# Rope queries and keys projected with head dimensions on partitions, halves exchanged by transfers; score banks from two to three, projection banks from two to one

### What is the reference?

```python
# x: 8 x 512 x 128, layer-normed; wqkv 128 x 3072; 16 heads of 64
qkv = jnp.einsum('bsh,hf->bsf', x, wqkv).reshape(b, s, 3, H, D)
q, k, v = (qkv[:, :, 0], qkv[:, :, 1], qkv[:, :, 2])
q, k = rope_alternate(q, pos), rope_alternate(k, pos)
q = q / jnp.sqrt(jnp.float32(D))
logits = jnp.einsum('bqhd,bkhd->bhqk', q, k)
probs = jax.nn.softmax(logits + causal, axis=-1)
ctx = jnp.einsum('bhqk,bkhd->bqhd', probs, v).reshape(b, s, H * D)
return jnp.einsum('bsf,fh->bsh', ctx, wo)

def rope_alternate(inputs, position):          # 32 angles per position
    first, second = jnp.split(inputs, 2, axis=-1)
    return jnp.concatenate([first * cos - second * sin, second * cos + first * sin], axis=-1)
```

### What does the change do?

- Queries and keys: the weights are the stationary operand and x^T the moving one, so a projection gives 128 head dimensions (two heads) x 512 positions, already laid out as qT and kT. An item is now one pair of heads, not one tile of positions; the number of items and of their matmuls stays. The transposes of rotated tiles are gone.
- ScalarE copies the projection from its bank into `straight`. Four transfers from the queue of SyncE, 32 partitions x 512 each, write it to `crossed` with the halves of each head exchanged.
- VectorE multiplies `straight` by cosines, GpSimd multiplies `crossed` by signed sines one place later, VectorE adds the two into qT or kT two places later.
- The scale of queries goes into the weights once, in the stage before.
- Scores get three banks, projections one.

```diff
-    rope = np.stack([np.concatenate([cos, cos], 1), np.concatenate([-sin, sin], 1)], 1)
+    which = np.arange(P) % half
+    sign = np.where(np.arange(P) % DH < half, np.float32(-1), np.float32(1))
+    rope = np.stack([cos.T[which], sin.T[which] * sign[:, None]], 1)
...
-        rope_sb = keep("rope_sb", [P, TILES, 2, DH])
+        rope_sb = keep("rope_sb", [P, 2, N])
...
                             if (it, s) in CAST_AT:
                                 c = CAST_AT[it, s]
                                 act.wait_ge(s_w2, 16 * (c + 1))
+                                if c == 0:
+                                    nc.scalar.activation(chunk, chunk, ACT.Copy, scale=DH ** -0.5).then_inc(s_scaled, 1)
+                                    act.wait_ge(s_scaled, 1)
...
-            byc = sb("r_byc", [P, 2, 512])
-            bys = sb("r_bys", [P, 2, 512])
-            turned = sb("r_turned", [P, 2, 512])
+            straight = sb("r_straight", [P, 2, N])
+            crossed = sb("r_crossed", [P, 2, N])
+            by_cos = sb("r_by_cos", [P, 3, N])
...
-            PROJ = [(w, t) for t in range(TILES) for w in "qk"] + [("v", t) for t in range(TILES)]
-            NQK = 2 * TILES
+            PROJ = [(w, i) for i in range(HQ) for w in "qk"] + [("v", t) for t in range(TILES)]
+            NQK = 2 * HQ
...
-            RT_LAG = 2
-
-            sring = Ring(sem, "rope_scores", 2, [(p, n, e) for p in range(HP) for n in range(NS) for e in range(2)])
+            MUL_LAG, ADD_LAG = 1, 2
+            CROSSINGS = P // half
+
+            sring = Ring(sem, "rope_scores", 3, [(p, n, e) for p in range(HP) for n in range(NS) for e in range(2)])
             pring = Ring(sem, "rope_probT", 2, [(p, n) for p in range(HP) for n in range(5)])
-            qring = Ring(sem, "rope_proj", 2, [(b, *key) for b in range(B) for key in
-                                               [("x",)] + [key for u in range(2) for n in range(len(PROJ)) for key in
-                                                           [("q", u, n)] + [("t", u, n - RT_LAG)] * (0 <= n - RT_LAG < NQK)]])
+            qring = Ring(sem, "rope_proj", 1, [(b, *key) for b in range(B) for key in
+                                               [("x",)] + [("q", u, n) for u in range(2) for n in range(len(PROJ))]])
             cring = Ring(sem, "rope_ctx", 1, list(range(HP)) + ["out"])
...
-            SB, QB, PB, CB = bank[0:2], [bank[2], bank[6]], bank[4:6], bank[7:8]
+            SB, QB, PB, CB = [bank[i] for i in (0,1,6,)], [bank[i] for i in (2,)], bank[4:6], bank[7:8]
...
-            def turns(b, u, k):
-
-                return b * NQK + (u * (NQK // 2) + k // 2)
+            def item(b, u, k):
+
+                return (2 * b + u) * NQK + k
...
-                        c = ("qkv".index(w) * 2 + u) * 512
-                        for m, (a, w2) in enumerate(SPLIT):
-                            ins = nc.tensor.matmul(QB[qring.slot((b, "q", u, n))][:, :], xnT_r[a][:, t * P:(t + 1) * P],
-                                                   wqkv2[w2][:, c:c + 512], start=(m == 0), stop=(m == len(SPLIT) - 1))
+                        dst = QB[qring.slot((b, "q", u, n))]
+                        for m, (hl, xl) in enumerate(SPLIT):
+                            if w == "v":
+                                c = 2 * INNER + u * 512
+                                ins = nc.tensor.matmul(dst[:, :], xnT_r[xl][:, t * P:(t + 1) * P], wqkv2[hl][:, c:c + 512],
+                                                       start=(m == 0), stop=(m == len(SPLIT) - 1))
+                            else:
+                                c = "qk".index(w) * INNER + (u * HQ + t) * P
+                                ins = nc.tensor.matmul(dst[:, :], wqkv2[hl][:, c:c + P], xnT_r[xl][:, :],
+                                                       start=(m == 0), stop=(m == len(SPLIT) - 1))
                         qring.fill(ins, (b, "q", u, n))
-                        k = n - RT_LAG
-                        if 0 <= k < NQK:
-                            pe.wait_ge(s_turn[k % 2], turns(b, u, k) + 2)
-                            qring.wait_empty(pe, (b, "t", u, k), 0)
-                            for m in range(4):
-                                ins = nc.tensor.transpose(QB[qring.slot((b, "t", u, k))][:, m * P:(m + 1) * P], turned[:, k % 2, m * P:(m + 1) * P],
-                                                          ident[:, :])
-                            qring.fill(ins, (b, "t", u, k))
 
                     def scores(b, p, n):
+                        if n == 0:
+                            pe.wait_ge(s_rot, item(b, p // HQ, 2 * (p % HQ) + 2))
...
-                        if p < HP and p % HQ == 0:
-                            qring.wait_freed(pe, (b, "t", p // HQ, NQK - 1), 0)
...
-                        k = n - RT_LAG
-                        if not 0 <= k < NQK:
                             return
-                        w, t = PROJ[k]
-                        qring.wait_full(act, (b, "t", u, k), 0)
-                        src = QB[qring.slot((b, "t", u, k))][:, :].rearrange("p (m q) -> p m q", q=P)
-                        p0 = u * HQ
-                        if w == "q":
-                            ins = nc.scalar.activation(qT[:, p0:p0 + HQ, t * P:(t + 1) * P], src, ACT.Copy, scale=DH ** -0.5)
-                        else:
-                            ins = nc.scalar.activation(kT[:, p0:p0 + HQ, t * P:(t + 1) * P], src, ACT.Copy)
-                        qring.free(ins, (b, "t", u, k))
+                        g = item(b, u, n)
+                        qring.wait_full(act, (b, "q", u, n), 0)
+                        if g >= 2:
+                            act.wait_ge(s_cos, g - 1)
+                            act.wait_ge(s_sin, g - 1)
+                        ins = nc.scalar.activation(straight[:, g % 2, :], QB[qring.slot((b, "q", u, n))][:, :], ACT.Copy)
+                        qring.free(ins, (b, "q", u, n))
...
-                    def add(b, u, k):
-                        qring.wait_freed(pool, (b, "q", u, k), 0)
-                        if k >= 2:
-                            qring.wait_full(pool, (b, "t", u, k - 2), 0)
-                        nc.gpsimd.tensor_tensor(turned[:, k % 2, :], byc[:, k % 2, :], bys[:, k % 2, :], ALU.add)\
-                            .then_inc(s_turn[k % 2], 1)
+                    def by_sin(b, u, n):
+                        k = n - MUL_LAG
+                        if not 0 <= k < NQK:
+                            return
+                        g = item(b, u, k)
+                        pool.wait_ge(s_crossed[g % 2], 16 * CROSSINGS * (g // 2 + 1))
+                        nc.gpsimd.tensor_tensor(crossed[:, g % 2, :], crossed[:, g % 2, :], rope_sb[:, 1, :], ALU.mult)\
+                            .then_inc(s_sin, 1)
 
                     def begin():
-                        for k in range(NQK):
-                            add(0, 0, k)
+                        for n in range(len(PROJ)):
+                            by_sin(0, 0, n)
...
-                    def rotate(b, u, k):
-                        if k >= NQK:
-                            return
-                        w, t = PROJ[k]
-                        qring.wait_full(dve, (b, "q", u, k), 0)
-                        dve.wait_ge(s_turn[k % 2], turns(b, u, k) + 1)
-                        qk = QB[qring.slot((b, "q", u, k))]
-                        hd = 512 // DH
-                        nc.vector.tensor_tensor(byc[:, k % 2, :].rearrange("p (h d) -> p h d", d=DH),
-                                                qk[:, :].rearrange("p (h d) -> p h d", d=DH),
-                                                over(rope_sb[:, t, 0, :], hd), ALU.mult)
-                        ins = nc.vector.tensor_tensor(
-                            bys[:, k % 2, :].rearrange("p (h s d) -> p h s d", s=2, d=half),
-                            qk[:, :].rearrange("p (h s d) -> p h s d", s=2, d=half)[:, :, ::-1, :],
-                            rope_sb[:, t, 1, :].rearrange("p (s d) -> p s d", s=2).unsqueeze(1)
-                            .broadcast_to([P, hd, 2, half]), ALU.mult)
-                        qring.free(ins, (b, "q", u, k))
+                    def rotate(b, u, n):
+                        k = n - ADD_LAG
+                        if 0 <= k < NQK:
+                            g = item(b, u, k)
+                            w, i = PROJ[k]
+                            dve.wait_ge(s_cos, g + 1)
+                            dve.wait_ge(s_sin, g + 1)
+                            nc.vector.tensor_tensor((qT if w == "q" else kT)[:, u * HQ + i, :], by_cos[:, g % 3, :],
+                                                    crossed[:, g % 2, :], ALU.add).then_inc(s_rot, 1)
+                        if n < NQK:
+                            g = item(b, u, n)
+                            qring.wait_freed(dve, (b, "q", u, n), 0)
+                            if g >= 3:
```

(81 more changed lines are left out.)

### What did one profiled run look like?

How to read it: one execution, slowest core, us unless ns; L and a number is a source line. 1 busy time by engine, 2 the same in 40 slices (tenths; PEclk the granted TensorE clock), 3 DMA queues, 4 the chain that set the end, 5 groups by cost and what they waited for, 6 DMA issues and landing times.

```text
span 1637.0 us, 27914 instructions
## 1 busy us (share of the span) xinstructions
PE 1408.4 (86%) x10650; PEld 1099.9 (67%) x10650; DVE 945.2 (58%) x2411; ACT 723.2 (44%) x1863; POOL 550.7 (34%) x797
## 2 busy tenths in 40 slices
PE   5998989889998987889999789899889898889864
PEld 4686869677785874666767567667567666667542
DVE  3635555464545555676565766666666666665523
ACT  3334142423324113656455564554555564565421
POOL 1212112020202114455454454454454454553310
PEclk8999989999999998999999999999999999999975
DMA  5510000000000000000000000000000000000000
GB/s 175 84 37 14 1 1 1 1 1 1 1 1 1 1 1 1 1 1 2 1 2 1 1 1 1 1 14 1 1 1 1 12 3 1 1 2 1 14 1 13
DMA packets 18355, 16.42 MB, mean 10 GB/s; under 512 B 3568, under 2 KB 16176, under 8 KB 17840
## 3 DMA queue, kind: packets, MB, share of 16 engines
q1 hardware_dynamic: 16608, 13.32, 3.3%
q10 hardware_dynamic: 1616, 1.32, 0.3%
HBM read 10.44 MB, written 4.19 MB: 9 GB/s over the span
## 4 chain that ended last, share of the span: by engine, by line
PE 36%; DVE 12%; ACT 11%; issue 2%; POOL 1%; POOLq 0%; DVEq 0%; PEldq 0%
PE bank L1482 9%; PE bank L1518 9%; ACT r_prob L1581 8%; PE bank L1459 5%; PE bank L1501 4%; DVE r_ntop L1680 4%; PE bank L1541 4%; PE bank L1467 2%; DVE r_bys L1667 1%; DVE r_byc L1664 1%; PE bank L1487 1%; DVE rows L214 1%; ACT r_probT L1592 1%; PE bank L513 1%; PE bank L463 1%
## 5 line engine op out<-in xcount | busy, mean ns | idle before, releaser
L1581 ACT ACTIVATE r_prob<-bank,r_ntop 128x512 f32<-128x512 f32 (+3 forms) x512 | 264.4, 525 | 342.7 <-DVE r_ntop L1680 342.7
L1636 POOL TENSOR_SCALAR r_prob<-r_prob,r_inv 128x128 f32<-128x128 f32 (+3 forms) x512 | 262.5, 536 | 183.5 <-DVE r_inv L1690 183.0
L1680 DVE TENSOR_REDUCE r_ntop<-bank 128x1 f32<-128x512 f32 (+3 forms) x512 | 220.8, 483 | 105.1 <-PE bank L1487 104.0
L1482 PE MATMUL bank<-r_kT,r_qT 64*128 64x256 f32 (+1 forms) x1536 | 202.5, 374 | 85.6 <-ACT r_prob L1581 85.5
L1618 POOL TENSOR_TENSOR r_turned<-r_byc,r_bys 128x512 f32<-128x512 f32 x128 | 166.6, 1301 | 323.7 <-DVE r_bys L1667 322.8
L1482 PEld LDWEIGHTS bank<-r_kT,r_qT 64*128 64x128 f32 x1536 | 130.0, 187 | 133.4 <-issue 117.0
L1501 PE MATMUL bank<-ident,r_prob 128*128 128x128 f32 x1280 | 184.5, 284 | 14.1 <-ACT r_probT L1592 13.3
L1190 POOL TENSOR_TENSOR prob<-prob,inv 128x392 f32<-128x392 f32 x64 | 55.3, 867 | 375.0 <-DVE inv L1264 375.0
L1501 PEld LDWEIGHTS bank<-ident,r_prob 128*128 128x128 f32 x1280 | 141.9, 143 | 39.6 <-ACT r_probT L1592 24.6
L1518 PE MATMUL bank<-r_probT,r_vals 128*64 128x512 f32 (+3 forms) x1024 | 153.4, 442 | 5.8 <-DVE r_probT L1701 3.4
L1131 ACT ACTIVATE prob<-shifted 128x392 f32<-128x392 f32 x64 | 34.5, 539 | 242.2 <-DVE shifted L1257 242.2
(11 more groups left out here) (231 smaller groups left out, 2360.7 us busy)
## 6 DMA issues: line engine op xcount, KB each, us to landing
out_dram<-x SPq DMA_DIRECT2D x8, 256.0 KB, 2.6
wqkv_sb<-in_L_attn_a_w_qkv_dram SPq DMA_DIRECT2D x1, 1536.0 KB, 8.2
wide<-in_L_attn_b_wqkv_dram SPq DMA_DIRECT2D x3, 512.0 KB, 3.7
unmixed<-cmat SPq DMA_DIRECT2D x8, 128.0 KB, 3.1
wide<-unmixed SPq DMA_DIRECT2D x1, 1024.0 KB, 4.8
mixed<-wide SPq DMA_DIRECT2D x1, 1024.0 KB, 4.4
cmat<-mixed SPq DMA_DIRECT2D x8, 128.0 KB, 5.9
wo_sb<-in_L_attn_a_w_out_dram ACTq DMA_DIRECT2D x1, 512.0 KB, 5.2
```

Of the source, the lines that this page charges most:

```text
L1482: nc.tensor.matmul(dst[e][:, at + lo:at + hi], qT[rows[e], p, t * P:(t + 1) * P], kT[rows[e], p, lo:hi], start=(lo == 0), stop=False, skip ...
L1581: ins = nc.scalar.activation(prob[:, p % 2, e, OFF[t]:OFF[t] + w], SB[sring.slot((p, n, e))][:, at:at + w], ACT.Exp, bias=ntop[:, p % 2, e ...
L1636: ins = nc.gpsimd.tensor_scalar(row, row, inv[:, p % 2, e, t:t + 1], 1.0, ALU.mult, ALU.mult)
L1680: ins = nc.vector.tensor_reduce(ntop[:, p % 2, e, t:t + 1], SB[sring.slot((p, n, e))][:, at:at + w], AX_X, ALU.max, negate=True)
```

### What were the times without the change?

| | before |
|---|---|
| median of three runs | 1641.89 us |
| the profiled execution | 1638.77 us, span 1637.0 us |
| TensorE matmul (PE) busy | 1408.4 us, 86% |
| TensorE weight load (PEld) busy | 1099.9 us, 67% |
| VectorE (DVE) busy | 945.2 us, 58% |
| ScalarE (ACT) busy | 723.2 us, 44% |
| GpSimd (POOL) busy | 550.7 us, 34% |
| chain of waits by engine | PE 36%, DVE 12%, ACT 11%, issue 2%, POOL 1% |

### What was expected?

The prediction took TensorE to set the rope stage's pace where nothing interferes, with a new ScalarE and VectorE loop returning most of its saving: 1642 - 115 + 100 = 1627 us, range 1570 to 1685.

### Did it help?

The kernel now needs 3.1% more time.

The changed kernel takes 1697.27 us (median of four runs, 1696.6 to 1701.96) against 1642.27 us for the kernel before in the same comparison: a ratio of 1.0307, 95% interval 1.0264 to 1.0351. It is slower, and the time lies above the predicted range.

A forecast was written before the change was run, and what follows sets the result against it.

The forecast's parts named there:

- 77 for the transposes: Rope stage, TensorE: removing the transposes of rotated tiles, four taking 0.60 us, saves at most 77 us over 128 items.
- 40 for the third score bank: Rope stage, TensorE: third scores wait on the first head's exponentials, not the second's; 40 credited of 85.6 us of waits.
- a loop between ScalarE and VectorE: Rope steps: cosine product waits for ScalarE's copy, next maxima stand behind; about 12.9 us with three rotations, mean 12.2.
- the give-back of 100: Over 64 rope steps of 14.6 us, the new loop takes back about 100 of TensorE's 115 us saving.
- No wait: Rope stage: GpSimd's sine product and the exchanges have some 8 us, two places of projection, to finish; no wait expected.
- TensorE's feed-forward work was to disappear in the slack of the loop: Rope steps: TensorE has 2 us of slack in the loop, in which its share of the feed-forward work disappears.
- A few microseconds: Start of the rope stage: first projections, with one bank and nothing beside them, cost a few microseconds more.
- The rival: Rope steps: loop 0.8 us longer each, nothing else hidden, 51 us less shorter value steps, about 1675 us; slower overall 0.37.

### Why was the prediction wrong?

**The main cause.** The change made VectorE's cosine product wait for ScalarE's copy of the same projection, at the same place of the order, and VectorE's next maxima stand behind that product while ScalarE's next exponentials stand behind the maxima. Both engines work in order, so they stood still for each other in turn: VectorE idled 162.7 us for the copies. The changed kernel took 1697.27 us, a ratio of 1.0307 to the kernel before. Moving the product one place later took the wait down to 1.8 us and the time to 1665.67 us, ratio 1.0117; letting the product read the bank ahead of the copy took it to 1653.14 us, ratio 1.0042 (95% interval 1.0018 to 1.0066). That is the larger part of the 55 us lost. The second part is another wait in order: on GpSimd two small operations of the next batch's norm stood behind a sine product that waited for its transfer. With the product from the bank and these two operations ahead of the sine product the kernel took 1638.85 us, ratio 0.9951 (0.9923 to 0.9979).

**The step that failed.** The prediction credited TensorE with 115 us, 77 for the transposes and 40 for the third score bank, and gave back about 100 for a loop between ScalarE and VectorE: 15 us faster. The kernel became 55 us slower. TensorE's account between the first and the last maximum of scores shows where (us; the profiled executions):

| | before | after | product from the bank | that, and norm early |
|---|---|---|---|---|
| stretch | 919.9 | 964.2 | 917.8 | 897.3 |
| TensorE busy | 806.5 | 788.8 | 786.8 | 775.7 |
| TensorE idle | 113.4 | 175.4 | 131.0 | 121.6 |
| granted clock | 0.99 | 0.96 | 0.97 | 0.98 |

By the forecast, 77 us of work should have gone, and 60 of waiting come (100 less 40). Waiting grew by 62; the work fell by 18. So in this account the term that was mis-sized most is the gain from the transposes, and the give-back of 100 came out in size. That it did is in part luck, since it left out waits and dearer products that came, and let feed-forward work disappear that did not (below). Outside the stretch the first projections took 10.7 us more. The account is no experiment: had the work fallen by more, the loop might have turned part of it into waiting.

**The transposes at 77 us: too much.** In the kernel before, a group of four transposes starts at 1110.56 us and is busy 0.60 us, but the next group starts before it ends:

```profile
1111.04 0.66 PE L1501 MATMUL bank<-ident,r_prob 128*128 128x128 f32 x4
```

The end of the group overlaps what follows, so it holds TensorE 0.48 us and not 0.60: an estimate of 61 us for 128 items, of which 18 arrived. The other matmuls then became dearer, in the average of each group: the scores' from 374 to 389 ns, those of the values from 442 to 457, the projections' from 495 to some 517, while the granted clock of the stretch fell from 0.99 to 0.96. With the product from the bank and the norm's operations early it was 0.98, and the work of the stretch 775.7 us.

**The third score bank at 40 us: right as a wait.** TensorE's wait for exponentials fell from 85.5 to 47.3 us, and in the changed kernel with two banks for scores and two for projections it was 109.4 us.

**Where the steps gained and lost.** Medians over the batches, from the first maximum of one step to that of the next; the last row is the last batch, whose steps from the fifth on have no projections beside them:

| step of the batch | before | after | product from the bank |
|---|---|---|---|
| first (three rotations) | 12.35 us | 13.44 us | 11.95 us |
| second (three rotations) | 19.95 us | 20.98 us | 20.07 us |
| third (two rotations, one value) | 15.75 us | 17.90 us | 18.28 us |
| fourth (values) | 11.99 us | 11.98 us | 12.19 us |
| fifth (three rotations) | 15.51 us | 17.19 us | 15.79 us |
| sixth (three rotations) | 14.26 us | 15.27 us | 13.08 us |
| seventh (two rotations, one value) | 13.18 us | 14.18 us | 13.31 us |
| eighth (values) | 13.42 us | 12.38 us | 12.77 us |
| fifth, last batch | 11.4 us | 10.5 us | 10.5 us |

Every step with rotations became longer in the median, by 1.0 to 2.2 us. Where only values are projected there is no loss, and the eighth step gained 1.0 us. In the last batch the fifth step gained 0.9 us, and with the banks put back to two and two it took 11.4 us again, so that gain is the bank's. In the steps with rotations TensorE's shorter work became waiting: it waits 95.2 us for ScalarE's copies of transposed probabilities, which stand in the same loop.

**The loop was foreseen, and its length was right where its products were not slowed.** The prediction put a step with three rotations at 12.9 us against 12.1. The first steps of the third, fifth and seventh batches have no feed-forward work on VectorE and took 12.1 us each before. In the fifth batch all three cosine products took 0.69 us and the step 12.7 us. In the third and the seventh one of the three took 1.33 us, and the step 13.4 us: what the product lost beside GpSimd, the step lost too.

**The give-back.** Three things of it were missed or are open:

- The cosine product was taken at 0.69 us. It averages 0.844 us, and VectorE's products and sums of the rotation are busy 33 us more than its two products before.
- "No wait" was expected for the sine product, since it had 8 us to finish. VectorE waited 15.9 us for it and 15.7 us for the norm's operations queued behind it on GpSimd. Without the transfers the kernel took 1683.33 us, so they cost some 14 us; the reasoning had asked whether a transfer lands in time for its own reader, not what else the waiting engine has behind it.
- TensorE's feed-forward work was to disappear in the slack of the loop, and VectorE's partly to lengthen it. The first did not come: the medians of all steps with rotations grew. The second is not shown: in the second batch's fifth step VectorE has no feed-forward work at all, and the step went from 14.1 to 16.5 us.

"A few microseconds" for the first projections was too low as well: they take 10.7 us more. Without the transfers, or with two projection banks, it is some 5 us more, so each gives about half.

**The rival was named and under-weighted.** The prediction's strongest way to the other side was the loop hidden by nothing, 1675 us. It had the right mechanism and was still 22 us short. It put some 33 us on the steps, which took 44.3 more, and nothing on the first projections, which took 10.7 more.

**TensorE's clock.** In the 800 us from 700 to 1500 us the granted clock read 0.98 to 1.00 in each 100 us before and 0.95 to 0.98 after. In one place of the changed kernel TensorE waited 1.73 us and the stretch behind it had a granted clock of 0.66 over 5 us, so part of it ran at 1.2 GHz: sixteen matmuls of values took 3.22 us there and 2.38 us in the next step. That this cost follows from the waits is likely from the order of events and was not shown; no run set it apart.

### What carries over to other kernels?

When an operation changes what it waits for, write down which operations of the same engine stand behind it and who waits for those; a wait of an engine with 40% idle time can close a loop that is longer than the busiest engine's work. Move such an operation one place later, or let it read the earlier result, before crediting any work taken from the busiest engine. Size the matmuls to be removed by the distance from their start to the next group's start. Judge small order repairs with the main loop removed: the same edit gave nothing clear of the noise in it and 15 us without it.

### What did the runs show of the hardware?

A product on VectorE with both operands in SBUF was slowed beside GpSimd; the same product with one operand in PSUM was not. The views by tile of the changed kernel and of the one with the product from the bank (duration min/median/max in ns):

```profile
L1671 DVE TENSOR_TENSOR r_by_cos<-r_straight,rope_sb x128: 676/693/1761, 626.7 to 1567.6; 128x512 f32<-128x512 f32 x128
```

```profile
L1671 DVE TENSOR_TENSOR r_by_cos<-bank,rope_sb x128: 675/683/693, 618.1 to 1517.7; 128x512 f32<-128x512 f32 x128
```

The median is nearly the same; the mean goes from 685 to 844 ns by the 45 that took over 0.71 us. All of these began while GpSimd was in an instruction; the 65 of the 128 that did not took at most 0.69 us. One of these, GpSimd's operation first:

```profile
1129.73 1.28 POOL L1622 TENSOR_TENSOR r_crossed<-r_crossed,rope_sb 128x512 f32<-128x512 f32 x1 [1.14 <-DMA r_crossed<-r_straight]
```

```profile
1130.42 1.13 DVE L1671 TENSOR_TENSOR r_by_cos<-r_straight,rope_sb 128x512 f32<-128x512 f32 x1 [1.04 <-ACT r_straight L1574]
```

GpSimd ends at 1131.01 us, and VectorE, which started at 1130.42, ends at 1131.55, about 0.54 us behind it. Of the 47 products that began inside an instruction of GpSimd, 0.2 us or more before its end, 44 ended 0.53 to 0.55 us behind it. The other three had begun within 0.1 us of its start; they took 0.69 us and GpSimd's product 1.9 instead of its usual 1.3. So the later of the two seems to wait for the earlier. GpSimd's scalings of probabilities also grew, from 536 to 586 ns on average. The Trainium skill, "SBUF — State Buffer", section "SBUF: two separate sides", says that a VectorE operation with two SBUF inputs and a GpSimd operation that reads SBUF exclude each other for the whole instruction. The durations here agree with that.

The transfers from SBUF to SBUF of 64 KB over 32 partitions landed 1.9 to 3.4 us after their issue, 2.0 us in the median, four of them at a time.
